# Moving the second image's part B beside the first image's taps, late constants to the end of the load queue, and half of the staging copies to ScalarE's DMA queue

### Which function is being tuned?

```python
def reference(x, ...):              # x: 16 x 128 x 56 x 56, float32
    x = x + L0(gn(x)); x = x + L1(gn(x)); return x

def L0(x):                          # "part B" below: k, v, w of one image
    k = relu(bn(conv3x3(x, ke_w, groups=8)))                 # ke
    w = relu(bn(conv1x1([x, k], em1_w, groups=2)))           # em1
    w = gn(conv1x1(w, em2_w, groups=2) + em2_bias)           # em2, then group statistics over the image
    v = bn(conv1x1(x, c1_w, groups=2))                       # c1
    y = sum over 9 taps t of shifted(v, t) * repeat(w[t], 8) # the taps
    y = relu(bn(y)); a = softmax of a small MLP on mean(y + k)
    return y * a[0] + k * a[1]

def L1(x):                          # deformable 3x3 convolution, group norm, relu
    offset = conv3x3(x, offset_w) + offset_b
    samp = bilinear samples of x at 9 offset places per pixel
    return relu(gn(conv(samp, deform_w)))
```

### Which lines change?

The second image's chunks 0 and 1 leave the first image's part B and the steps between it and the taps; all seven chunks of the second image are now spread over the taps. SyncE issues quarters 0 and 1 of each staged group, and ScalarE issues quarters 2 and 3: for the first two groups behind the first normalisation, for each later one behind the k activation of the chunk that was the last to read the buffer. The late constants are issued after the copies of both images.

```diff
+SP_QUARTERS = 2
...
-        if c == CHUNKS:
-
-            k = ke(1, 0)
-            turn = [*em1(0, c - 1), k[0], ("em2", 0, c - 2), ("h_low", 0, c - 1), ("w_stats", 0, c - 2), k[1]]
-        elif c > CHUNKS:
-            turn += k[2:]
         out += turn
...
-    k = ke(1, 1)
-    out += [("w_moments", 0), ("w_mean", 0), k[0], ("w_var", 0), ("w_scale", 0), ("diag", 0, 0), k[1], ("diag", 0, 1)]
-    out += [("rows", 0, 0), ("weights", 0, 0), k[2], k[3], ("diag", 0, 2), ("rows", 0, 1), ("weights", 0, 1), *c1(1, 0)]
-    out += [("rows", 0, 2), ("weights", 0, 2), *c1(1, 1), *em1(1, 0), ("h_low", 1, 0)]
+    out += [("w_moments", 0), ("w_mean", 0), ("w_var", 0), ("w_scale", 0), ("diag", 0, 0), ("rows", 0, 0), ("diag", 0, 1)]
+    out += [("weights", 0, 0), ("rows", 0, 1), ("diag", 0, 2), ("weights", 0, 1), ("rows", 0, 2), ("weights", 0, 2)]
 
     rest = []
-    for s in range(2, CHUNKS + 2):
-        conv = s < CHUNKS
+    for s in range(CHUNKS + 2):
+        conv, mixed = s < CHUNKS, 1 <= s <= CHUNKS
...
-                    for i in range(QUARTERS):
+                    for i in range(SP_QUARTERS):
...
             stage_image(0)
+            stage_image(1)
             for tile, name in LOADS[EARLY_LOADS:]:
                 sp.dma_start(tile, dram[name]).then_inc(late_in.sem, 16)
-            stage_image(1)
...
+            def stage_group(n, g):
+
+                cs, b = KE_GROUPS[n][g], KE_BUFFER[n][g]
+                act.wait_ge(xp_ready.sem, xp_ready.value(n, min(g + 1, 2)))
+                size = (len(cs) * ROWS + 2) * PADW - 2
+                for i in range(SP_QUARTERS, QUARTERS):
+                    rows = xp_of[n][i * QUARTER:(i + 1) * QUARTER].rearrange("p h w -> p (h w)")
+                    for col in range(COLS):
+                        at = cs[0] * ROWS * PADW + col
+                        act.dma_start(stage[b][col * QUARTER:(col + 1) * QUARTER, i, 0:size], rows[:, at:at + size]
+                                      ).then_inc(staged[g].sem, 16)
+
+            def stage_after(n, c):
+
+                groups = [(m, g) for m in range(IMAGES) for g in range(len(KE_GROUPS[m]))]
+                for m, g in groups[2:]:
+                    held = max(at for at in groups[:groups.index((m, g))] if KE_BUFFER[at[0]][at[1]] == KE_BUFFER[m][g])
+                    if (n, c) == (held[0], KE_GROUPS[held[0]][held[1]][-1]):
+                        stage_group(m, g)
...
                 if stage_name == "x_norm":
                     normalise_x(*at)
+                    if at[0] == 0:
+                        stage_group(0, 0)
+                        stage_group(0, 1)
                 elif stage_name == "k":
                     k_relu(*at)
+                    stage_after(*at)
```

More of the change, by code:

```diff
@@ L236, in work_order @@
         rest += ke(1, s)[1:2] if conv else []
-        rest += em1(1, s - 1) if s <= CHUNKS else []
+        rest += em1(1, s - 1) if mixed else []
         rest += ke(1, s)[2:] if conv else []
-        rest += [("h_low", 1, s - 1)] if s <= CHUNKS else []
+        rest += [("h_low", 1, s - 1)] if mixed else []
         rest += c1(1, s) if conv else []
-        rest += [("em2", 1, s - 2)]
+        rest += [("em2", 1, s - 2)] if s >= 2 else []
     cost = {"ke": 4, "em1": 4, "c1": 2, "em2": 2}
```

### Where does the old version spend its time?

How to read it: one execution, slowest core, us unless ns; L and a number is a source line. 1 busy time by engine, 2 the same in 40 slices (tenths; PEclk the granted TensorE clock), 3 DMA queues, 4 the chain that set the end, 5 groups by cost and what they waited for, 6 DMA issues and landing times.

```text
span 588.3 us, 7803 instructions; the slowest of 8 cores (583.8 to 588.3 us)
## 1 busy us (share of the span) xinstructions
PE 487.2 (83%) x2454; PEld 306.5 (52%) x2454; DVE 362.2 (62%) x815; ACT 347.4 (59%) x805; POOL 190.9 (32%) x404
## 2 busy tenths in 40 slices
PE   0498617899961799788999887999999999999990
PEld 0343202455541434466777665554567667876760
DVE  3403205599999768875776897352665666666504
ACT  1274400243333101798899896675898899999823
POOL 1000000177676226565543362130321344221000
PEclk9999957999995799789999999999999999999995
DMA  8766540421000000000000000000000002000002
GB/s 184 200 151 142 142 106 0 110 60 42 22 0 0 3 1 14 10 1 2 1 0 2 2 1 3 1 10 5 10 1 0 2 2 109 2 1 1 1 0 114
DMA packets 10405, 21.44 MB, mean 36 GB/s; under 512 B 3189, under 2 KB 5257, under 8 KB 10232
## 3 DMA queue, kind: packets, MB, share of 16 engines
q1 hardware_dynamic: 10360, 20.89, 13.8%
HBM read 5.27 MB, written 3.21 MB: 14 GB/s over the span
## 4 chain that ended last, share of the span: by engine, by line
PE 47%; DVE 15%; ACT 15%; SPq 9%; issue 8%; DMA 3%; POOL 1%; ACTq 0%; POOLq 0%; DVEq 0%
PE pair L1599 9%; PE pair L1610 8%; SPq L757 8%; PE pair L1638 6%; PE pair L1583 6%; ACT pair L1001 5%; PE pair L1566 4%; PE pair L1567 3%; ACT S L1005 3%; ACT sampled L979 3%; PE pair L1621 3%; PE pair L1530 3%; DMA stage<-xp 2%; DVE S L1338 2%; DVE S L1348 2%
## 5 line engine op out<-in xcount | busy, mean ns | idle before, releaser
L1001 ACT ACTIVATE pair<-pair 121x560 f32<-121x560 f32 (+1 forms) x180 | 124.0, 689 | 35.5 <-PE pair L1638 35.2
L1599 PE MATMUL pair<-S,gT 121*128 121x225 f32 (+3 forms) x416 | 131.3, 399 | 1.2 <-DVE S L1348 0.5
L1338 DVE SCALAR_TENSOR_TENSOR S<-pair,S 121x280 f32<-121x280 f32 (+1 forms) x180 | 86.7, 481 | 73.5 <-ACT S L1005 72.4
L1610 PE MATMUL pair<-sampled,def_w 128*128 128x280 f32 (+2 forms) x378 | 123.8, 416 | 0.7 <-ACT sampled L979 0.7
L979 ACT ACTIVATE sampled<-pair 128x225 f32<-128x225 f32 (+2 forms) x208 | 83.8, 404 | 14.7 <-PE pair L1599 13.6
L1229 DVE SCALAR_TENSOR_TENSOR xp<-pair,gw,vp 128x448 f32<-128x448 f32 x119 | 77.4, 678 | 12.6 <-PE pair L1567 11.7
L1005 ACT ACTIVATE S<-pair 121x280 f32<-121x280 f32 (+1 forms) x180 | 78.7, 437 | 0.1
L1610 PEld LDWEIGHTS pair<-sampled,def_w 128*128 128x128 f32 x378 | 69.6, 190 | 13.8 <-issue 1.5
L1599 PEld LDWEIGHTS pair<-S,gT 121*128 121x128 f32 x416 | 67.2, 190 | 13.6 <-ACT sampled L979 3.4
L835 POOL TENSOR_TENSOR y_im<-y_im,xp 128x448 f32<-128x448 f32 x42 | 44.8, 1067 | 53.2 <-DVE xp L1235 47.8
L835 POOL TENSOR_TENSOR xp<-xp 128x448 f32<-128x448 f32 x42 | 46.3, 1102 | 32.1 <-DVE xp L1235 28.0
(11 more groups left out here) (155 smaller groups left out, 659.4 us busy)
## 6 DMA issues: line engine op xcount, KB each, us to landing
stage<-xp SPq DMA_DIRECT2D x48, 130.2 KB, 2.6
stage<-xp SPq DMA_DIRECT2D x72, 72.2 KB, 2.1
x<-in_x SPq DMA_DIRECT2D x2, 896.0 KB, 7.8
out<-d_im SPq DMA_DIRECT2D x1, 1568.0 KB, 5.2
x<-in_x SPq DMA_DIRECT2D x2, 672.0 KB, 9.4
out<-vp SPq DMA_DIRECT2D x3, 448.0 KB, 3.6
def_w<-in_def_w SPq DMA_DIRECT2D x1, 576.0 KB
sel<-in_sel SPq DMA_DIRECT2D x1, 429.6 KB
```

What stands on the lines that cost most here:

```text
L1001: nc.scalar.activation(both, both, ACT.Abs).then_inc(ax_ready.sem, 1)
L1338: nc.vector.scalar_tensor_tensor(to, bank[2 * (q % 2) + 1][0:SRC, 0:columns(q // TAPS)], -1.0, to, ALU.add, ALU.mult).then_inc(p_ready.sem, 1)
L1599: mm(bank[BANKS["sample", i, k][0][0]][:, 0:nt * SIZE[b] * SIZE[j]], gT[:, j, :], s_of(i)[:, t0:t0 + nt, :, START[j]:START[j] + SIZE[j]], ...
L1610: last = mm(bank[BANKS["conv", i, p][0][0]][:, 0:n], def_w[:, t, :], samples_of(i)[:, t, at:at + n], start=t == 0, stop=t == TAPS - 1)
```

### How fast was the old version?

| | before |
|---|---|
| median time | 589.97 us |
| span of the profiled execution (slowest core) | 588.3 us |
| spans of the 8 cores | 583.8 to 588.3 us |
| busy share TensorE / VectorE / ScalarE / GpSimd | 83% / 62% / 59% / 32% |
| chain that ended last: TensorE / VectorE / ScalarE / SyncE's DMA issues / DMA | 47% / 15% / 15% / 9% / 3% |
| staging copies, SyncE | 48 of 130.2 KB, 72 of 72.2 KB |

### Did it help?

Run time went down by 1.7%.

The changed kernel takes 579.31 us, against 589.91 us for the kernel before, run beside it; the ratio is 0.9826, with a 95% interval of 0.9811 to 0.984. That is 10.6 us or 1.7% less, and the span of the profiled execution falls from 588.3 to 577.2 us. In some executions the cores of one die run at a lower granted clock and the time is longer (one of the seven of the kernel before that stand beside the first four experiments took 614.30 us, at 0.86 to 0.88 on that die); the medians include such executions and the ratios leave them out.

The account below looks back on a forecast made before the run. The prediction took TensorE's in-order queue to bound the kernel where the change acts. Gains of 18 and 5 us, together 23, less 4 and 3 us given back, made 16 us: 573 us, range 562 to 586 us.

Parts of the forecast that it names:

- The stall: In the first image's part B, taking the second image's 3x3 row out of TensorE's queue saves about 18 us.
- The shorter chain to the first tap: Between mean and first tap, moving out the second image's work cuts 14.1 us to 9, so 5 us more.
- The tap stage: Beside the taps, about 8.5 us of moved work costs 4 us, as VectorE limits the last taps.
- ScalarE's issues: In the first image's part B, seven groups of six copy issues between k and v cost 3 us.

Follow-up runs that it names:

- the first four experiments: Four runs against the kernel before: loads last alone, 568.80 us; new order alone, 577.25; new order and loads, 576.69; loads last and ScalarE's share, old order, 574.66.

### Why was the prediction right in direction, and its gain too large?

The main cause first. Before the change TensorE, which works its queue in order, stood 17.77 us at a 3x3 row of the second image, and the last two w products of the first image, its statistics and all its taps stood behind that row. The row's staged copy was late because four constants were loaded between the copies of the two images: the last load's issue held SyncE's queue 6.85 us, and the last of the twelve copies that the row needs took 12.6 us to land. With the loads alone moved behind the copies, and nothing else, the kernel took 568.80 us against 590.69 us, a ratio of 0.9638 (0.9608 to 0.9667). The whole change removes the same stall and reaches only 579.31 us, because its other two parts cost time: with the new order and the loads it took 576.69 us, 7.9 us more than with the loads alone, and ScalarE's share of the copies adds the last 2.6 us. The gain is 1.7%; the prediction gave a change within 2% a chance of 0.23 and held more than 2% faster to be likelier.

**The stall: right in size, wrong in what had to be done.** The prediction took 18 us off the path because the row leaves the first image's queue. The mean of the statistics came 18.3 us earlier. But the prediction did not price the loads, though the stall ended with a DMA and the queue's timeline had the 6.85 us issue just ahead of it. The order is one way to remove the stall and the loads are another; with the new order alone the kernel took 577.25 us and with the loads alone 568.80 us. The stall also cost more than its own length: behind it TensorE ran 5.3 us at a mean granted clock of 0.53, and 8.65 us passed from the row's start to the mean. With the loads alone moved the clock stayed at 1.00 there and 6.62 us passed.

**The shorter chain to the first tap: half of it came.** The prediction took 5 us off the 14.1 us between the mean and the first tap, and left 9, since the second image's rows leave it. It became 11.75 us (77.13 to 88.88), so 2.3 us. The first of three small products that make the taps' weights starts 3.85 us after the mean in both kernels: the rows ahead of it had filled time in which TensorE would have waited for VectorE anyway. And the mean granted clock is 0.54 in this stretch after the change, so the three products take 1.62 to 1.65 us each, where with matmuls on constants put in ahead of them to keep the clock up they took 0.81 to 0.89; by estimate that is 2.4 us, and without it 9.3 us would be left, close to the prediction's 9. VectorE's first tap product, which the prediction did not look at, gained more: from the mean to it 16.8 us became 12.9.

**The tap stage: the step that failed.** The prediction charged 4 us for 8.5 us of moved work, as "VectorE limits the last taps". The stage grew by 11 us, from 60.4 to 71.3. VectorE's busy time stayed at 57 us and its waits for TensorE's tap products rose from 2.8 to 14.6 us: TensorE, 41.40 of 42 us busy already in the stretch that the prediction read, took the moved work at full price and became the stage's only limit. It had only 2.3 us free in the whole stage before (busy 58.10 of 60.40 us), so at least 6 of the 8.5 us had to lengthen it, by estimate. VectorE was indeed busier in the last 18.6 us of the taps before (17.93 against 16.91 us), but that left TensorE 1.7 us free there. 2.3 of the 11 us are the clock: the granted clock was 0.50 in the first 6.1 us of the taps (1.2 of 2.4 GHz), after a stretch from 68 to 88.9 us in which TensorE was busy 9.25 us. With matmuls on constants put into that stretch the clock stayed at 1.00 and the stage took 69.0 us, which leaves 8.6 us for the moved work, the 8.5 us of the estimate. The Trainium skill (TensorE: Matmul & The Clock Gate, "What's actually happening") says that the gate halves the clock of an idle TensorE and gives it back when it is busy; the trace agrees.

**A tail that was not counted.** The prediction put nothing for what follows the last tap. From the last tap product to the first step of the sum that follows the attention, 12.0 us became 14.2 by the medians of the cores. Two em2 (w products) of the second image now run behind the last tap, where before one of them ran ahead of it; that they are the cause was not tried.

**ScalarE's issues: right in size.** The prediction charged 3 us for seven groups of six issues that stand between k and v in the first image's part B; five of them do, as the first two stand behind the first normalisation. With SyncE issuing all copies and the rest of the change kept, the kernel took 576.69 us, 2.6 us less (3.4 by the ratios to the kernel before, 0.9769 against 0.9826). With the old order kept, the loads moved and ScalarE's share added it took 574.66 us, against 568.80 us with the loads alone; by the ratios (0.9734 against 0.9638) the share cost 5.7 us there. It brought nothing back that shows, as the prediction said, for TensorE's chunks had hardly waited for the copies. The Trainium skill (DMA: Bandwidth & Descriptors, "Issuing engines are not separate DMA queues") says that copies issued by several engines run on the same 16 DMA engines, so that a second issuer saves only the time to issue. The trace agrees in that the landing takes longer with two issuers, by the profile's lines on staging copies (count, KB each, median us to landing), before and after:

```profile
stage<-xp SPq DMA_DIRECT2D x48, 130.2 KB, 2.6
stage<-xp SPq DMA_DIRECT2D x72, 72.2 KB, 2.1
```

```profile
stage<-xp SPq DMA_DIRECT2D x24, 130.2 KB, 4.7
stage<-xp ACTq DMA_DIRECT2D x24, 130.2 KB, 4.8
stage<-xp SPq DMA_DIRECT2D x36, 72.2 KB, 2.9
stage<-xp ACTq DMA_DIRECT2D x36, 72.2 KB, 3.0
```

In sum the prediction has the first tap 20 us earlier (18 and 5, less 3) and loses 4 us behind it. Measured by the medians of the cores, VectorE's first tap product is 23.0 us earlier and 13 us are lost behind it (11 in the stage, 2 in its tail). The time comes out 10.6 us lower, not 17. The prediction had 3 us too little gain ahead of the first tap and 9 us too little loss behind it; the two errors work against each other, and that the time came out no further off is in part luck.

### What carries over to other kernels?

When an in-order engine waits for a DMA, look first at what stands ahead of that DMA in its own queue: here transfers that nobody needed yet cost about 21 us, and moving one line ahead of them gave more than reordering the compute. Work that is moved beside a stage costs its full time on an engine that is already busy there from end to end, even if another engine looks like the limit. DMA issues put into the stream of an engine delay every activation behind them, so they belong where that engine has nothing on the path.

### What did the runs show of the hardware?

The issue of one small load (12.2 KB), the last of four, held SyncE's queue 6.85 us, where a staging copy took 0.6 us to issue; issued 72 us later behind the copies, again as the last of the four, it held the queue 6.84 us, with nothing waiting. Whether the loads ahead of it cause this was not tried. One copy issued behind the loads took 12.6 us to land on the core shown (12.6 to 12.9 on all 8), where those issued just before and after it took under 4 us; the last copy of the next group took 7.2 us. Two queues issuing staging copies together nearly doubled the landing time of the larger copies, from 2.6 to 4.7 and 4.8 us. And 18 of the small matmuls meant to keep the clock, 36 instructions in the trace, took 4.18 us at full clock, 0.12 us each, which was enough to hold up the chain that they were to help.
